# Second weight's loads on ScalarE's queue, a dense layout for its integers, and products of zeros at the start

**Profile.** One profiled execution on the slowest core, in us unless ns is written; L12 is line 12 of the kernel. 1 busy time (PEld: TensorE's weight loads), 2 busy tenths in 40 slices (PEclk: granted clock), 3 DMA queues, 4 the chain that ended last, 5 costly groups with the idle time before them and its releaser, 6 DMA issues.

```text
span 277.5 us, 2957 instructions; the slowest of 8 cores (271.9 to 277.5 us)
## 1 busy us (share of the span) xinstructions
PE 256.8 (93%) x1138; PEld 182.3 (66%) x1138; DVE 185.7 (67%) x216; ACT 96.1 (35%) x123; POOL 20.9 (8%) x29
## 2 busy tenths in 40 slices
PE   2999999999999998959999769989989999999993
PEld 2788886688888876747878548768777544444441
DVE  1484649798869939859689497699876544444432
ACT  3464532445353524354324435522734310000000
POOL 0320003012011101020110110110000000000000
PEclk9999999999999999997999979999999999999998
DMA  7999964583784953946947938734269511122222
GB/s 135 293 318 281 318 207 113 185 270 81 222 264 90 270 174 76 312 144 177 272 119 217 268 84 231 223 85 142 80 181 276 188 64 63 65 76 76 78 76 76
DMA packets 17518, 47.64 MB, mean 172 GB/s; under 512 B 2080, under 2 KB 2080, under 8 KB 14944
## 3 DMA queue, kind: packets, MB, share of 16 engines
q1 hardware_dynamic: 17424, 47.19, 56.6%
q0 software_dynamic: 80, 0.26, 0.3%
HBM read 43.25 MB, written 4.19 MB: 171 GB/s over the span
## 4 chain that ended last, share of the span: by engine, by line
PE 43%; DVE 34%; DMA 20%; issue 1%; ACT 1%; SPq 0%; ACTq 0%
PE bank L560 21%; DMA w_raw<-w 19%; DVE w_ints L390 12%; DVE w_split L356 7%; DVE w_part L377 6%; PE bank L477 5%; PE bank L479 5%; PE bank L478 5%; DVE w_inverse L385 5%; PE bank L516 3%; DVE y_part L396 2%; PE bank L546 1%; DVE w_scale L383 1%; DMA x_raw<-x_turned 1%; PE bank L486 1%
## 5 line engine op out<-in xcount | busy, mean ns | idle before, releaser
L477 PE MATMUL bank<-w_split,x_split 128*128 128x512 f32 x252 | 100.7, 400 | 9.1 <-DVE w_split L356 8.9
L479 PE MATMUL bank<-w_split,x_split 128*128 128x512 f32 x252 | 99.4, 395 | 0.0
L478 PE MATMUL bank<-w_split,x_split 128*128 128x512 f32 x252 | 99.3, 394 | 0.0
L286 ACT ACTIVATE w_split<-w_raw 128x512 fp32r<-128x512 f32 x68 | 42.6, 629 | 103.9 <-DMA w_raw<-w 93.8
L477 PEld LDWEIGHTS bank<-w_split,x_split 128*128 128x128 f32 x252 | 48.0, 190 | 23.3 <-DVE w_split L356 12.2
L560 PE MATMUL bank<-w_ints,y_turned 128*128 128x512 bf16 x256 | 58.3, 387 | 0.0
L356 DVE TENSOR_TENSOR w_split<-w_raw,w_split 128x512 fp32r<-128x512 f32 x64 | 43.0, 673 | 22.2 <-ACT w_split L286 21.9
L479 PEld LDWEIGHTS bank<-w_split,x_split 128*128 128x128 f32 x252 | 48.1, 191 | 10.4
L478 PEld LDWEIGHTS bank<-w_split,x_split 128*128 128x128 f32 x252 | 48.2, 191 | 9.8
L377 DVE TENSOR_REDUCE w_part<-w_raw 128x128 f32<-128x2048 f32 x16 | 36.6, 2285 | 25.8 <-DMA w_raw<-w 25.8
L560 PEld LDWEIGHTS bank<-w_ints,y_turned 128*128 128x128 bf16 x256 | 24.3, 96 | 32.6
(11 more groups left out here) (42 smaller groups left out, 71.9 us busy)
## 6 DMA issues: line engine op xcount, KB each, us to landing
w_raw<-w SPq DMA_DIRECT2D x68, 256.0 KB, 4.9
w_raw<-w SPq DMA_DIRECT2D x16, 1024.0 KB, 7.3
x_raw<-x_turned SPq DMA_DIRECT2D x16, 256.0 KB, 6.5
x_again<-x SPq DMA_DIRECT2D x4, 1024.0 KB, 6.8
out<-result SPq DMA_DIRECT2D x16, 256.0 KB, 2.5
labels<-label SPq DMA_DIRECT2D x1, 0.5 KB, 6.1
a_raw<-lora_a,a_row POOLq DMA_INDIRECT x1, 6.9
```

The costliest lines, as they stand in the source:

```text
L286: copy(w_split[:, i % SPLIT, 0, :], w_raw[:, i % RAW, :], ACT.Copy).then_inc(w_high_ready, 1)
L477: mm(bank[:, :], x_split[:, t, 0, c, :], w_split[:, s, 0, :], start=c == 0, stop=False)
L478: mm(bank[:, :], x_split[:, t, 0, c, :], w_split[:, s, 1, :], start=False, stop=False)
L479: return mm(bank[:, :], x_split[:, t, 1, c, :], w_split[:, s, 0, :], start=False, stop=False)
```

**Timings so far.**

- time, median of 3: 280.18 us (277.54 to 280.91)
- profiled execution: 279.31 us, slowest core's span 277.5 us
- busy TensorE / VectorE / ScalarE: 256.8 / 185.7 / 96.1 us
- idle of VectorE ahead of the 16 maxima (L377), ended by the DMA: 25.8 us
- idle of VectorE ahead of the 64 low halves (L356), ended by ScalarE: 21.9 us
- chain that ended last: PE 43%, DVE 34%, DMA 20%
- loads of `w` / of a second-weight block, issue to landing (median): 4.9 / 7.3 us
- DMA in the stretch from 14 to 21 us: 320 GB/s, share 1.01

**Task.**

```python
h = x @ w.T + ((x @ A[label]) @ B.T) * 0.5        # w 2048 x 2048, rank 32
w_scale = max(abs(w2), axis=-1) / 127             # per row of w2, 2048 x 2048
w_int = clip(round(w2 / w_scale))
h_scale = max(abs(h), axis=-1) / 127
h_int = clip(round(h / h_scale))
out = x + (h_int @ w_int.T) * h_scale * w_scale.T
```

**Patch.** SyncE no longer loads the second weight. ScalarE issues blocks 0 and 1 after its work on part 9, and block j + 2 when mult(j) is done, just ahead of the rounding of block j; the rounding stands one part earlier in ScalarE's order. The integers are stored chunk by chunk, so that the 512 columns of one product lie side by side, where they had lain two elements apart. TensorE runs eight products of a blank (zeroed) tile into bank 7 before the first real one.

```diff
@@ -65,6 +65,8 @@
     x_after = [range(0 if i == 0 else x_by[i - 1], x_by[i]) for i in range(len(x_by))]
     A_AT = 12
     DOWN_AT = 12
+    W2_AT = 9
+    WARM = 8
 
 
     pieces = [("top", 0), ("top", 1)]
@@ -105,7 +107,7 @@
         y = sb("y", [P, NT, (NQ - 1) * BANK], F32, NT * (NQ - 1) * BANK * 4)
         quarter_bytes = C * BANK * 2
         w2_at = base[0]
-        w2_ints = sb("w2_ints", [P, NQ, PAIRS, BANK, 2], BF16, NQ * quarter_bytes)
+        w2_ints = sb("w2_ints", [P, NQ, C, BANK], BF16, NQ * quarter_bytes)
         w2_raw = sb("w2_raw", [P, 2, PAIRS, P, 2], F32, 2 * C * P * 4)
         w2_scale = sb("w2_scale", [P, D], F32, D * 4)
         ring_at = base[0]
@@ -133,6 +135,7 @@
         low_parts = over("low_parts", [2 * R, T], F32, low_at)
         ident = over("ident", [P, P], F32, low_at + T * 4)
         spread = over("spread", [2 * R, P], F32, low_at + T * 4 + P * 4)
+        blank = over("blank", [P, BANK], BF16, w2_at)
 
         y_whole = [over(f"y_whole{t}", [P, D], I16, x_at + t * tile_bytes) for t in range(NT)]
         y_turned = [over(f"y_turned{t}", [P, C, P], BF16, x_at + t * tile_bytes + 4096) for t in range(NT)]
@@ -145,6 +148,7 @@
 
         constants_ready = sem("constants_ready")
         pool_step = sem("pool_step")
+        blank_ready = sem("blank_ready")
         label_loaded = sem("label_loaded")
         a_loaded = sem("a_loaded")
         x_loaded = [sem(f"x_loaded{c}") for c in range(C)]
@@ -207,12 +211,6 @@
             def load_x(c):
                 sp.dma_start(x_raw[:, c, :], x_turned[c]).then_inc(x_loaded[c], DMA)
 
-            def load_w2(j):
-                if j >= 2:
-                    sp.wait_ge(w2_scaled, j - 1)
-                sp.dma_start(w2_raw[:, j % 2, :, :, :].rearrange("p g n i -> p (g n i)"), w2[j]
-                             ).then_inc(w2_loaded[j % 2], DMA)
-
             load_w(0)
             load_x(0)
             load_w(1)
@@ -224,13 +222,8 @@
                 for c in x_after[i]:
                     load_x(c)
                 load_w(i)
-            load_w2(0)
-            load_w2(1)
-            for i in range(len(x_after) - RAW, STREAM):
-                if i + RAW < STREAM and i + RAW >= len(x_after):
-                    load_w(i + RAW)
-                if piece_at.get(i, ("", 0))[0] == "mult" and piece_at[i][1] + 2 < NB:
-                    load_w2(piece_at[i][1] + 2)
+            for i in range(len(x_after), STREAM):
+                load_w(i)
             for t in range(NT):
                 sp.wait_ge(y_done, 3 * NT + t + 1)
                 sp.dma_start(x_again[t][:, :], x[t * P:(t + 1) * P, :]).then_inc(x_again_loaded[t], DMA)
@@ -285,10 +278,16 @@
                     wait_used(act, i - SPLIT)
                 copy(w_split[:, i % SPLIT, 0, :], w_raw[:, i % RAW, :], ACT.Copy).then_inc(w_high_ready, 1)
 
+            def load_w2(j):
+                act.dma_start(w2_raw[:, j % 2, :, :, :].rearrange("p g n i -> p (g n i)"), w2[j]
+                              ).then_inc(w2_loaded[j % 2], DMA)
+
             def w2_round(j):
                 q, m = divmod(j, PER_Q)
                 act.wait_ge(w2_scaled, j + 1)
-                ints = w2_ints[:, q, :, m * P:(m + 1) * P, :]
+                if j + 2 < NB:
+                    load_w2(j + 2)
+                ints = w2_ints[:, q, :, m * P:(m + 1) * P]
                 copy(ints, ints.bitcast(I16), ACT.Copy).then_inc(w2_ready, 1)
 
             def take_y(q, t):
@@ -310,6 +309,9 @@
                 if i < len(x_after):
                     for c in x_after[i]:
                         x_high(c)
+                if i == W2_AT:
+                    load_w2(0)
+                    load_w2(1)
                 if i == A_AT:
                     act.wait_ge(a_loaded, DMA)
                     copy(a_halves[:, :, 0, :], a_raw[:, :, :], ACT.Copy).then_inc(a_high_ready, 1)
@@ -321,10 +323,10 @@
                         for t in range(NT):
                             take_y(q, t)
                 for j in range(NB):
-                    if scaled_at[j] + 2 == i:
+                    if scaled_at[j] + 1 == i:
                         w2_round(j)
             for j in range(NB):
-                if scaled_at[j] + 2 >= STREAM:
+                if scaled_at[j] + 1 >= STREAM:
                     w2_round(j)
             early_ints(0)
             early_ints(1)
@@ -387,8 +389,9 @@
             def w2_mult(j):
                 q, m = divmod(j, PER_Q)
                 step.settle()
-                v.tensor_tensor(w2_ints[:, q, :, m * P:(m + 1) * P, :].bitcast(I16), w2_raw[:, j % 2, :, :, :],
-                                w2_inverse[:, :].unsqueeze(1).unsqueeze(3).to_broadcast([P, PAIRS, P, 2]), ALU.mult
+                ints = w2_ints[:, q, :, m * P:(m + 1) * P].bitcast(I16).rearrange("p (g i) n -> p g i n", i=2)
+                v.tensor_tensor(ints, w2_raw[:, j % 2, :, :, :].rearrange("p g n i -> p g i n"),
+                                w2_inverse[:, :].unsqueeze(1).unsqueeze(1).to_broadcast([P, PAIRS, 2, P]), ALU.mult
                                 ).then_inc(w2_scaled, 1)
 
             def y_top(t):
@@ -433,6 +436,7 @@
                 v.tensor_tensor(result[n % RESULTS][:, :], result[n % RESULTS][:, :], x_again[t][:, cols], ALU.add
                                 ).then_inc(result_ready, 1)
 
+            v.memset(blank[:, :], 0.0).then_inc(blank_ready, 1)
             does = {"top": w2_top, "scale": w2_scales, "mult": w2_mult, "y_top": y_top}
             for i in range(STREAM):
                 w_low(i)
@@ -557,10 +561,14 @@
                 else:
                     pe.wait_ge(o_taken, n - 3)
                 for c in range(C):
-                    last = mm(out_bank(n)[:, :], y_turned[t][:, c, :], w2_ints[:, q, c // 2, :, c % 2],
+                    last = mm(out_bank(n)[:, :], y_turned[t][:, c, :], w2_ints[:, q, c, :],
                               start=c == 0, stop=c == C - 1)
                 last.then_inc(o_done, 1)
 
+
+            pe.wait_ge(blank_ready, 1)
+            for n in range(WARM):
+                mm(banks[7][:, :], blank[:, 0:P], blank[:, :], start=True, stop=True)
             first_part()
             for i in range(1, (NQ - 1) * PARTS + together):
                 part(i)
```

**Predicted.** The prediction took a loop of VectorE work and one block transfer to bound the kernel from about 86 to 200 us. It added 6 us for rounding and about 2 us for sharing, forecasting 287 us, range 275 to 297.

**Effect.** The kernel now needs 1.8% more time.

The kernel after the change takes 285.18 us (median of 4 runs, 283.93 to 286.19), the kernel before beside it 280.38 us (median of 4). The ratio is 1.018, with a 95% interval of 1.013 to 1.023: 4.8 us slower. In some executions of any of these kernels one die runs longer at a lower clock; the ratios, and the differences in us worked out from them, leave these out, while the medians are of all runs, so the two can differ a little.

A forecast was written before the change was run, and what follows sets the result against it.

The forecast's parts named there:

- What bounds the stretch: From about 86 to 200 us, VectorE work and one transfer form the bounding loop, 19.9 us per two blocks.
- The rounding one part earlier: In the loop, ScalarE's 1.91 us rounding delays VectorE's next high half: 1.0 us more per loop, 6 us over six loops.
- The second queue: In the loop, stream loads share the odd block's bandwidth: 0 to 1.6 us per loop, about 2 us in all.
- Dense integers: In TensorE's second-layer products, dense integers save nothing: dense transposes 0.057 us per 128 columns, strided products 0.226 us per 512.
- The products of zeros: At the opening, the eight products save nothing: the second part starts after VectorE's low half of x, at 9.97 us.
- The strongest counter-case: Loop: odd block 2 us earlier, rounding hidden; six loops give back 12 us, 268 us; faster by over 2%: 0.24.

**Why the prediction was right in its direction and missed in two terms.**

The forecast was 287 us, the measured time 285.18 us: inside the range of 275 to 297 us, slower as forecast. The range is wide, and the likeliest outcome was held to be slower by over 2% (0.47), where 1.8% was measured. The kernel got slower for two causes of nearly the same size: ScalarE's rounding of a block, put one part earlier, costs 1.15% when it is the only edit, and the second weight's loads on a queue of their own cost 1.07%. The dense layout gives 0.8% back. The terms, one by one:

- **What bounds the stretch.** The prediction said that from 86 to 200 us the kernel goes round a loop of VectorE's work and the load of every second 1 MB block. That held, before and after: the chain of waits shows the loop in both, with transfers of 7.4 to 8.3 us before and 6.4 to 7.8 us after. Below, this second block of a pair is called the odd one.
- **The rounding one part earlier: the largest cost by a little, but over-sized.** The prediction took 1.0 us per loop and 6 us in all. The wait is there: in each loop VectorE waits for a high half that stands behind ScalarE's rounding of 1.91 us, 0.77 us with this edit alone and 1.15 us in the full change, where ScalarE also issues a load (0.33 us) ahead of the rounding. With this edit alone the kernel took 287.65 us beside 283.6 us (ratio 1.0115, 3.3 us); with only this edit taken back out of the full change the ratio fell from 1.018 to 1.005. The step that failed is the addition of the wait once per loop. The delayed multiplication also delays the odd block's load, by 0.92 us. It was then issued when the even block landed and not 1.5 us before, and it took 6.91 instead of 7.85 us, so the loop stayed at 19.34 us (19.33 with the old order). The stream ended only 1.3 us later, from the first loop and from the time behind the last multiplication. In the profiled execution of that kernel the larger part of the loss came by a way that the prediction did not have, TensorE's clock: on the slowest core TensorE was idle at the end of the stream (0.9 us, and then 1.6 us for the low half behind the last rounding) and then ran products 0.43 us apart instead of 0.23 us. The granted clock was 0.65 there, and the part from there on took 75.2 us where the other cores took 72.4 or 72.5 us. So the prediction had the right wait and the wrong way from it to the kernel's time; that its 6 us were only twice too large is in part luck.
- **The second queue: the right mechanism, 1 us too cheap.** The prediction took 0 to 1.6 us per loop and about 2 us in all, from bandwidth shared with the stream; six loops would make 0 to 9.6 us, and why 2 of these was not said. Alone it cost 3.0 us (ratio 1.0107), with the odd block at 8.39 instead of 7.85 us. With the stream's loads held until the block had landed, a block took 5.9 us instead of 7.5 us, so it is sharing and not the queue. The Trainium skill, "DMA: Bandwidth & Descriptors", section "Issuing engines are not separate DMA queues", says that loads from different engines run on the same 16 DMA engines and interleave; the 5.9 against 7.5 us agree with it. Sharing is what does the harm here: in one queue the block, which the chain waits for, stood ahead of stream loads that were not urgent.
- **Dense integers: wrong.** The prediction said that they save nothing, because dense transposes of 128 columns at 0.057 us scale to the 0.226 us of a strided product of 512. They saved 2.2 us alone (ratio 0.992): a product costs 0.2156 us dense and 0.2256 us strided. Scaling up by four also multiplied whatever an instruction costs besides its columns: if that part is the same for a transpose (0.0569 us) and a dense product (0.2156 us), it is about 4 ns, an estimate from these two, and counting it four times gives 0.227 us. That this came out near the strided product's 0.2256 us was a coincidence. The row that should have been used was a dense product of 512 columns in bf16, and there was none in the trace. The Trainium skill, "TensorE: Matmul & The Clock Gate", section "Wait — 56ns, not 53.3ns?", gives N / 2.4 GHz plus about 2.5 ns from start to start, 215.7 ns at 512; the 3.45 us for 16 dense products agree with it, and the strided ones are 10 ns above.
- **The products of zeros: right.** Alone they gave a ratio of 0.998 (0.995 to 1.002). They let the first twelve products run at the full rate, but the second part waits for the low half of x.
- **The strongest counter-case**, that two queues would land the odd block 2 us earlier, did not come: the queue alone made that block 0.5 us slower. In the full change the odd block did take 0.8 us less (6.66 instead of 7.46 us), but because it is issued later, as with the rounding alone, and the loop still grew from 18.86 to 19.44 us.

The outcome in one sum: the rounding's earlier place costs 1.15%, the second queue 1.07%, the dense layout gives 0.8% back and the zeros nothing that can be told. Together 1.3% to 1.5%, next to a measured 1.8% (1.3 to 2.3). The prediction's sum of about 8 us (288 us; the forecast said 287) had a rounding too dear by nearly 3 us, a queue too cheap by 1 us and a gain of 2.2 us missing.

**What to carry to other kernels.**

In an in-order engine, a long instruction that nobody waits for yet (the rounding) must not stand ahead of a short one that the pacing engine needs next; ask of every reordering which consumer is next in line. When loads share the DMA, one queue in the right order is a priority, and a second queue gives it away: move a load to its own queue only if the chain does not wait for it, or if the DMA is idle at that time. A cost per instruction may not be scaled by columns from a short instruction to a long one when the difference sought is some per cent.

**What the runs showed that was not expected.**

- A bf16 product whose moving rows have a stride of two elements (4 bytes) takes 0.2256 us for 512 columns, a dense one 0.2156 us; over 256 products 2.5 us. The float32 products of the stream, dense too, keep 0.227 us.
- A wait added to a loop that is closed by a transfer may come back whole. With the rounding alone earlier, the odd block's load went out 0.92 us later and took 0.94 us less, and the time was lost at the two ends of the loop's run and to TensorE's clock.
- Small idle times at the end of the stream can be dear. Before, with one idle time of 0.9 us there, all eight cores had a granted clock of 1.00 between 200 and 216 us; after, with an idle time of 0.8 to 1.2 us and one of 1.6 us on every core, six had 0.79 to 0.93, with products 0.43 us apart, and took 1.3 to 2.9 us longer for the rest than the two that kept 1.00. With the rounding alone earlier, one core of eight fell. Why some cores fall and others do not is not shown.
